# A seventh weight slot in a fused state-space, attention and mixture-of-LoRA kernel

## The chip, the cores and the metric

The kernel runs on all 8 cores of one Trainium2 chip. Each core takes 2 of the 16 sequences and all the weights; the cores exchange nothing. The metric is the device time of the slowest core in microseconds. It was 226.63 us before the change, the median of three runs (226.36 to 226.78).

## The reference

Three stages, all in float32, on 16 sequences of 128 tokens and 1024 features. A state-space kernel (64 complex states per token) gives `h`. Attention with 32 heads of 32 features adds to it, and a feed-forward layer with routed low-rank parts adds to that:

```python
h = 2.0 * einsum('chn,hnl->chl', C * B * (exp(dtA) - 1) / A, exp(dtA * ell)).real
q, k, v = split(layernorm(h) @ w_qkv.T + b_qkv)
attn = softmax(where(causal, q @ k.T * scale + alibi, -1e9))
h = h + (attn @ v) @ w_out.T + b_out
x = layernorm(h)
w = softmax(top2(x @ gate_w.T))              # 2 of 8 experts
h = h + x @ base_w.T + base_b + 2.0 * sum_e w_e * (x @ lora_A[e].T) @ lora_B[e].T
```

## The kernel before

All engines run programs written out by hand, and semaphores join them. Every large matmul is done as three: weights and activations are each split into a high part (the value cast to the short float32 format of TensorE, `fp32r`) and a low part (the value less the high part), and high times high, low times high and high times low are added up in one PSUM bank.

The weights come as 20 units of 1 MB, each `[128, 2048]` float32. In order of number: 0 to 3 are the V projection (VA0, VA1, VB0, VB1), 4 Q0, 5 K0, 6 K1, 7 Q1, 8 K2, 9 Q2, 10 K3, 11 Q3, 12 to 15 the output projection (OA0, OB0, OA1, OB1), and 16 to 19 the feed-forward (FA0, FB0, FA1, FB1). A Q or K unit serves two of the eight groups of four heads, so unit 10 holds the pieces "K6" and "K7". A unit passes through three steps:

- SyncE (SP) loads it into the raw buffer of its slot (`load_unit`, L188); unit u goes to slot u mod `NSLOT`, 6 slots of 16 KB a partition. SP issues the loads strictly in order of units, each behind a wait on the projection that frees the slot (`FREED_BY`, L78). Unit 18, and 19 behind it, wait for `w_used`, which TensorE sends in the middle of the output projection; the two LoRA loads (0.5 MB each) are issued just ahead of 18.
- ScalarE (ACT) casts it to the high part (`weight_high`, L158, the cast itself L162).
- GpSimd (POOL) subtracts, in four pieces of 512 columns, and writes the low part over the raw one (`weight_low_pool`, L165, the pieces L170). Units 2, 4 and 19 are done by VectorE (DVE) in one instruction instead (`weight_low_dve`, L177).

Casts and splits of units 6 and up lie inside eight rounds, one for each group of heads. In round g TensorE does the first piece of `FILL[g]` (matmuls of the next projections), transposes the exponentiated scores of round g, does the second piece, the scores of round g+1 (L937), transposes the inverse sums (`sums_turned`, L954), does the third piece, and multiplies the probabilities with V (L964). The scores of g+1 wait for the copies of the transposed probabilities of g (`probs`, DVE, L1251). ACT does the exponentials of g (L1128), the high part of the attended values (L1134), the Q piece, the casts that `CAST_EARLY[g]` names, then waits for the transposed sums and copies them (L1166), and then does the casts of `CAST_LATE[g]`. So a late cast stands directly ahead of the exponentials of g+1. DVE inverts the sums and spreads them (L1243, L1245), copies the probabilities, finishes the attended values of g-1, and masks and biases the scores of g+1 (`score`, L1234), for which it needs the bias table of g+1. POOL makes one such table a round (L865) and then the low parts that `SPLIT_IN[g]` names.

Behind round 7 TensorE finishes the output projection (L982), transposes the normed rows (L993), and does the feed-forward (L1022): FA0, the logits and low-rank inputs (L1003), FB0, the transposes of sequence 1, FA1, FB1, all for sequence 0, then sequence 1 and the LoRA terms (L1039). Beside it ACT casts unit 18 after `leave_normed(0)` and unit 19 after `gate_exp(0)`, POOL adds the base bias (L872) and splits 18 between its two additions, and DVE normalises, computes the gates of sequence 0 (`gates`, L1330 to L1346), and then splits unit 19.

Of the kernel before, what the change touches and what calls it, by code (L numbers as in the profile page):

```python
# [17 lines left out]
P = 128  # L18
BATCH, SEQ, NSTATE, DM = 16, 128, 64, 1024
CB = BATCH // NCORES  # L20
TOK = CB * SEQ
DK = DM // P
NHEAD, HD = 32, 32
HG = P // HD
# [13 lines left out]
NCH = SEQ // SC  # L38
# [10 lines left out]
OH = DM // 2  # L49
UNITS = ["VA0", "VA1", "VB0", "VB1", "Q0", "K0", "K1", "Q1", "K2", "Q2", "K3", "Q3",  # L50
         "OA0", "OB0", "OA1", "OB1", "FA0", "FB0", "FA1", "FB1"]
UNIT_AT = {name: k for k, name in enumerate(UNITS)}
NU, NSLOT = len(UNITS), 6
FREE_SLOTS = 3
POOL_PIECE = 512
LOW_ON_POOL = [0, 1, 3, 5] + list(range(6, NU - 1))
LOW_ON_DVE = [u for u in range(NU) if u not in LOW_ON_POOL]


# [15 lines left out]
ACC = ["VA.0", "VB.0", "VA.1", "Q0", "K0", "Q1"] + [name for parts in FILL for part in parts for name, a, b in part if b == ALL3]  # L75
ACC_AT = {name: k for k, name in enumerate(ACC)}

FREED_BY = dict(zip(range(NSLOT, 3 * NSLOT), (name for name in ("VA.1", "VB.1", "K1", "Q3", "Q5", "Q7") for _ in range(2))))  # L78
SPLIT_IN = {0: (6, 7), 1: (8, 9), 2: (10,), 3: (11,), 4: (12,), 5: (13, 14), 6: (15,), 7: (16, 17)}

CAST_EARLY = {0: (7,), 1: (8,), 2: (10,), 3: (11,), 4: (12,), 5: (13,), 6: (15,), 7: (16,)}
CAST_LATE = {1: (9,), 5: (14,), 7: (17,)}

BASE, END = 16512, 229368

# [23 lines left out]
class Memory:  # L109


    def __init__(self, nc):
        R = Region(nc, BASE, END)
        self.ident, self.mean_w, self.swap = R("ident", [P, P]), R("mean_w", [P, P]), R("swap", [P, P])
        self.bias = R("biases", [P, 4 * DK])
        self.phase = R("phases", [P, 2])
        self.first = R("ln_first_reciprocal", [P, 2, P])
        self.steps, self.spare = R("steps", [P, NJ]), R("spare", [P, 1])
        self.h_at = R.at
        self.H = R("h", [P, DK, CB, SEQ])  # L120
        self.x_at = R.at
        self.XH, self.XL = R("x_high", [P, DK, TOK], F32R), R("x_low", [P, DK, TOK], F32R)
        at = R.at
        self.AH, self.AL = R("att_high", [P, DK, TOK], F32R), R("att_low", [P, DK, TOK], F32R)
        A = Region(nc, at, R.at)
        self.cen, self.sq = A("centred", [P, DK, CB, SEQ]), A("squares", [P, DK, CB, SEQ])
        self.raw, self.low, self.high = [], [], []
        self.s4_at = None
        for k in range(NSLOT):
            if k == FREE_SLOTS:  # L130
                self.s4_at = R.at
            S = Region(nc, R.at, END)
            self.raw.append(R(f"w_raw{k}", [P, UNIT]))
            self.low.append(S(f"w_low{k}", [P, UNIT], F32R))
            self.high.append(R(f"w_high{k}", [P, UNIT], F32R))
        self.h2 = R("ff_h2", [P, CB, DM])
        self.rest_at = R.at
# [20 lines left out]
def weight_high(nc, act, M, S, u):  # L158

    k = slot_of(u)  # L160
    act.wait_ge(S.w_in[k], 16 * (u // NSLOT + 1))
    nc.scalar.copy(M.high[k][:, :], M.raw[k][:, :]).then_inc(S.w_high, 1)  # L162


def weight_low_pool(nc, pool, M, S, u):  # L165
    k = slot_of(u)
    pool.wait_ge(S.w_high, u + 1)
    for n in range(0, UNIT, POOL_PIECE):
        piece = slice(n, n + POOL_PIECE)
        ins = nc.gpsimd.tensor_tensor(out=M.low[k][:, piece], in0=M.raw[k][:, piece], in1=M.high[k][:, piece].bitcast(F32), op=ALU.subtract)  # L170
    ins.then_inc(S.w_low_p, 1)


def weight_low_dve(nc, dve, M, S, u):
    k = slot_of(u)
    dve.wait_ge(S.w_high, u + 1)
    nc.vector.tensor_tensor(M.low[k][:, :], M.raw[k][:, :], M.high[k][:, :].bitcast(F32), ALU.subtract).then_inc(S.w_low_d, 1)  # L177


def wait_unit(pe, S, u):  # L180

    if u in LOW_ON_POOL:
        pe.wait_ge(S.w_low_p, LOW_ON_POOL.index(u) + 1)
    else:
# [3 lines left out]
def load_unit(sp, M, S, weights, u):  # L188
    sp.dma_start(M.raw[slot_of(u)][:, :], weights[u]).then_inc(S.w_in[slot_of(u)], 16)


def s4d_and_norm(nc, block, M, S, banks, pack, biases, weights):
# [8 lines left out]
    R = Region(nc, M.s4_at, END)  # L201
# [37 lines left out]
    parts, v_ready = sem("w_parts"), sem("v_ready")  # L239
    filled, freed, freed_odd = sem("filled"), sem("freed"), sem("freed_odd")  # L240
# [67 lines left out]
    @block.sync  # L308
    def _(sp):
        sp.dma_start(inp[:, 0:2, :], pack[:, 0:2, :]).then_inc(in_sem, 16)  # L310
        sp.dma_start(inp[:, 2:, :], pack[:, 2:, :]).then_inc(rest_in, 16)
        load_unit(sp, M, S, weights, 0)
        sp.dma_start(M.bias[:, :], biases).then_inc(S.bias_in, 16)
        for u_free in range(1, FREE_SLOTS):
            load_unit(sp, M, S, weights, u_free)

        sp.wait_ge(g_ready, 2)
        load_unit(sp, M, S, weights, FREE_SLOTS)

        sp.wait_ge(parts, NCH)  # L320
        sp.wait_ge(sined, NCH)
        for u_late in range(FREE_SLOTS + 1, NSLOT):
            load_unit(sp, M, S, weights, u_late)

    @block.gpsimd
    def _(pool):
# [392 lines left out]
def attention_and_ffn(nc, block, M, S, banks, weights, la_gate, lora_bt, base_b, out_b, out):  # L719
# [5 lines left out]
    sem = lambda name: nc.alloc_semaphore("at_" + name)  # L725
    R = Region(nc, M.rest_at, END)
    lb, la = R("ff_lora_b", [ER, DM]), R("ff_lora_a_gate", [P, DK, LG])
    qT, kT = R("at_qT", [P, NQ, TOK]), R("at_kT", [P, 2, TOK])
    y = R("ff_result", [P, CB, 2, OH])
    vn_at = R.at  # L730
    vn = R("at_v", [P, CB, DM])
    scores_at = R.at
    sc, pt = [R(f"at_scores{c}", [P, HG, SEQ]) for c in range(CB)], [R(f"at_probsT{c}", [P, HG, SEQ]) for c in range(CB)]
    nb = [R(f"at_alibi{k}", [P, HG, SEQ]) for k in range(2)]
    rT = R("at_inverse_sumsT", [P, TOK])
    mn, sm, ri = R("at_minima", [P, CB, HG]), R("at_sums", [P, CB, HG]), R("at_inverse_sums", [P, CB, HG])
    rx = R("at_inverse_sums_by_feature", [P, CB, HG, HD])
# [10 lines left out]
    pw, wa, wb = R("ff_pair_weights", [P, CB, 4]), R("ff_first", [P, CB, NE]), R("ff_second", [P, CB, NE])  # L748
    z = R("ff_z", [P, CB, ER])
    zh, zl = (R(f"ff_zT_{part}", [P, CB, SEQ], F32R) for part in ("high", "low"))  # L750
    xn = R("ff_normed", [P, CB, DM])
    xT = nc.alloc_sbuf_tensor_at("ff_normedT", [P, DK, TOK], F32, offset=vn_at)
    stt, tt, ts = nc.vector.scalar_tensor_tensor, nc.vector.tensor_tensor, nc.vector.tensor_scalar
    S_BANK, T_BANK, PV = (2, 3, 4, 5), (4, 5), 6
# [7 lines left out]
    filled, left = sem("acc_filled"), sem("acc_left")  # L762
# [49 lines left out]
    def _(sp):  # L812
# [5 lines left out]
        for u in range(NSLOT, NU):  # L818
# [3 lines left out]
            else:  # L822
                if u - 1 in FREED_BY:

# [9 lines left out]
    @block.gpsimd  # L834
    def _(pool):
        steps = [0]

        def link(ins):
            steps[0] += 1
            ins.then_inc(pool_chain, 1)  # L840
            pool.wait_ge(pool_chain, steps[0])

        pool.wait_ge(M.s4_filled, NCH)
        weight_low_pool(nc, pool, M, S, 5)

        link(nc.gpsimd.iota(iot[:, :], pattern=[[1, SEQ]], base=1 - SEQ, channel_multiplier=0))
        for h in range(HG):
            slope = float(np.float32(1.0) / np.float32(2.0) ** np.float32((h + 1) * 8.0 / NHEAD))
            ins = nc.gpsimd.tensor_scalar(nb[0][:, h, :], iot[:, :], slope / QK_SCALE, None, ALU.mult)
        link(ins)  # L850
        nc.gpsimd.affine_select(out=nb[0][:, :, :], in_=nb[0][:, :, :], compare_op=ALU.is_ge, fill=-1e30, base=0,
                                pattern=[[0, HG], [-1, SEQ]], channel_multiplier=1).then_inc(nb_ready, 1)
        link(nc.gpsimd.memset(tri[:, :, :], 1.0))
        nc.gpsimd.affine_select(out=tri[:, :, :], in_=tri[:, :, :], compare_op=ALU.is_gt, fill=0.0, base=0,
                                pattern=[[1, NE], [-1, NE]], channel_multiplier=0).then_inc(tri_made, 1)

        pool.wait_ge(late_in, 32)
        pool.wait_ge(M.h_turned, 2 * CB)
        nc.gpsimd.tensor_tensor(out=h2[:, :, :], in0=h2[:, :, :], in1=spread(ob[:, :], 1, CB), op=ALU.add).then_inc(h_ready, 1)
        for g in range(NG):  # L860
            if g + 1 < NG:
                pool.wait_ge(nb_ready, g + 1)
                if g >= 1:
                    pool.wait_ge(scored, 2 * g)
                nc.gpsimd.tensor_scalar(nb[(g + 1) % 2][:, :, :], nb[g % 2][:, :, :], 0.5, 1.0, ALU.mult, ALU.mult)\  # L865
                    .then_inc(nb_ready, 1)
            for u in SPLIT_IN.get(g, ()):
                if u in LOW_ON_POOL:
                    weight_low_pool(nc, pool, M, S, u)
        def add_base(c):  # L870
            pool.wait_ge(xn_ready, c + 1)
            nc.gpsimd.tensor_tensor(out=h2[:, c, :], in0=h2[:, c, :], in1=bb[:, :], op=ALU.add).then_inc(h2b, 1)  # L872

        add_base(0)
        weight_low_pool(nc, pool, M, S, 18)
        pool.wait_ge(z_ready, 1)
        add_base(1)

# [224 lines left out]
    def _(act):  # L1103
# [96 lines left out]
        root(0)  # L1200
        norm(0)
        leave_normed(0)
        weight_high(nc, act, M, S, 18)
        root(1)
        nc.scalar.activation(pw[:, 1, 3:4], M.bias[:, 0:1], ACT.Exp, scale=0.0)
        norm(1)
        gate_exp(0)
        weight_high(nc, act, M, S, 19)
        leave_normed(1)
        leave_z(0)  # L1210
        gate_exp(1)
# [3 lines left out]
    def _(dve):  # L1215
# [144 lines left out]
        normed_low(0)  # L1360
        normalise(1)
        gates(0)
        weight_low_dve(nc, dve, M, S, 19)
        normed_low(1)
        low_z(0)
        gates(1)
# [73 lines left out]
```

## Time and profile before

| | |
|---|---|
| median of three runs | 226.63 us (226.36 to 226.78) |
| the profiled execution | 226.62 us |
| its span on the slowest core (6) | 224.9 us; all cores 221.8 to 224.9 us |
| busy on core 6 | PE 189.6, PE weight load 161.9, DVE 148.9, ACT 140.5, POOL 140.3 us |
| granted TensorE clock, mean | 0.976 to 0.992 by core |
| read from HBM | 23.71 MB |

The span goes from the first to the last instruction of a core; the profiled execution took 1.7 us more than the longest span. Busy time is a sum over the instructions of an engine. Matmuls overlap, so PE is best read by the starts of its instructions: a 512-column matmul starts 0.23 us behind the one before it while nothing holds the engine up. An entry in square brackets at the end of a row of a timeline is the time that the engine sat idle before it, and what released it.

### The profile page before, as it was taken

What the parts mean: (1) busy time and instruction counts of PE and PEld (TensorE: products, weight loads), DVE (VectorE), ACT (ScalarE), POOL (GpSimd) and SP (SyncE); (2) the same over time, 40 slices, a digit from 0 to 9 for tenths busy, and PEclk for the clock granted to TensorE, in tenths of its full rate; (3) what the DMA queues carried; (4) which work ended last, traced back from release to release, by engine and by line L of the source; (5) the groups of instructions that cost most, each with busy time, mean ns of one, the idle gap of its engine ahead of it and who ended that gap; (6) DMA issues with size and microseconds to landing.
All of it is one profiled execution on the core that took longest, in us unless ns stands there. A gap on an engine that the chain in (4) does not pass through costs nothing. (4 is left out here: it accounts for less than half of the span.)

```text
span 224.9 us, 4398 instructions; the slowest of 8 cores (221.8 to 224.9 us)
## 1 busy us (share of the span) xinstructions
PE 189.6 (84%) x1583; PEld 161.9 (72%) x1583; DVE 148.9 (66%) x457; ACT 140.5 (62%) x335; POOL 140.3 (62%) x116
## 2 busy tenths in 40 slices
PE   0003951999999999999999899999989999988995
PEld 0001420889989888998899889989867788867895
DVE  4999999679868986015536577776566363893611
ACT  2399988589666495255585967876958705860000
POOL 2000006999999969998544997685997964565000
PEclk9999978599999999999999999999999999999999
DMA  7970005000029004490069893083089008300112
GB/s 153 289 227 1 0 0 187 3 0 3 0 80 281 19 0 103 133 310 17 3 205 251 287 255 130 0 252 124 4 238 316 16 0 245 128 3 0 54 42 93
DMA packets 4629, 25.04 MB, mean 111 GB/s; under 512 B 640, under 2 KB 1024, under 8 KB 2048
## 3 DMA queue, kind: packets, MB, share of 16 engines
q1 hardware_dynamic: 4608, 24.76, 36.0%
q8 instruction: 13, 0.21, 0.4%
q14 instruction: 8, 0.07, 0.1%
HBM read 23.71 MB, written 1.05 MB: 110 GB/s over the span
## 5 line engine op out<-in xcount | busy, mean ns | idle before, releaser
L170 POOL TENSOR_TENSOR w_low<-w_raw,w_high 128x512 fp32r<-128x512 f32 x68 | 92.0, 1387 | 24.5 <-ACT w_high L162 24.5
L350 POOL TENSOR_TENSOR s_w<-s_g,s_e 128x512 f32<-128x512 f32 x16 | 23.1, 1474 | 33.0 <-ACT s_e L576 33.0
L162 ACT CAST w_high<-w_raw 128x2048 fp32r<-128x2048 f32 x20 | 37.9, 1901 | 4.9 <-DMA w_raw<-weights 4.9
L918 PE MATMUL banks<-x_high,w_low 128*128 128x256 f32 x128 | 33.0, 294 | 0.0
L918 PE MATMUL banks<-x_high,w_high 128*128 128x256 f32 x128 | 31.4, 282 | 0.0
L684 PEld LDWEIGHTS banks<-s_w,s_v 128*64 128x64 f32 x384 | 22.8, 211 | 7.6 <-issue 6.2
L1128 ACT ACTIVATE at_scores<-at_scores,at_minima 128x128 f32<-128x128 f32 x64 | 24.8, 390 | 5.2 <-DVE at_minima L1234 5.2
L684 PE MATMUL banks<-s_w,s_v 128*64 128x64 f32 x384 | 23.5, 288 | 5.3 <-POOL s_w L350 5.0
L918 PEld LDWEIGHTS banks<-x_high,w_low 128*128 128x128 f32 x128 | 24.3, 190 | 1.4 <-issue 1.2
L654 PE MATMUL banks<-mean_w 128*128 128x512 f32 x14 | 7.7, 714 | 20.7 <-DVE s_e L451 20.7
L918 PEld LDWEIGHTS banks<-x_high,w_high 128*128 128x128 f32 x128 | 24.4, 191 | 0.1
L654 PEld LDWEIGHTS banks<-mean_w 128*128 128x128 f32 x14 | 3.2, 239 | 24.4 <-issue 24.4
L918 PE MATMUL banks<-x_low,w_high 128*128 128x256 f32 x128 | 17.9, 282 | 0.0
L918 PEld LDWEIGHTS banks<-x_low,w_high 128*128 128x128 f32 x128 | 16.4, 191 | 0.0
L1234 DVE CUSTOM_DVE_ANT_0 at_scores<-banks,at_alibi 128x128 f32<-128x128 f32 x64 | 14.2, 286 | 2.9 <-issue 2.9
L1022 PE MATMUL banks<-w_high,x_low 128*128 128x512 f32 (+1 forms) x40 | 14.2, 355 | 1.7 <-DVE w_low L177 1.3
L1022 PE MATMUL banks<-w_high,x_high 128*128 128x512 f32 (+1 forms) x40 | 13.9, 348 | 0.0
L1022 PE MATMUL banks<-w_low,x_high 128*128 128x512 f32 (+1 forms) x40 | 13.9, 347 | 0.0
L614 ACT ACTIVATE s_decay<-s_r 128x128 f32<-128x128 f32 x64 | 12.9, 292 | 0.0
L1251 DVE COPY at_probsT<-banks 128x512 f32<-128x512 f32 x16 | 10.3, 682 | 3.5 <-PE banks L946 3.4
L1128 ACT ACTIVATION_READ_ACCUMULATOR at_scores<-at_scores,at_minima 128x1 f32 x64 | 12.0, 188 | 0.0
L1224 DVE TENSOR_SCALAR at_kT<-banks,biases 128x128 f32<-128x128 f32 x16 | 4.8, 343 | 10.2 <-PE banks L918 10.2
(205 smaller groups left out, 432.6 us busy)
## 6 DMA issues: line engine op xcount, KB each, us to landing
w_raw<-weights SPq DMA_DIRECT2D x20, 1024.0 KB, 9.8
out<-ff_result SPq DMA_DIRECT2D x3, 256.0 KB, 2.0
ff_lora_a_gate<-la_gate SPq DMA_DIRECT2D x1, 544.0 KB, 11.9
at_out_b<-out_b SPq DMA_DIRECT2D x1, 512.0 KB, 4.8
ff_base_b<-base_b SPq DMA_DIRECT2D x1, 512.0 KB, 6.1
ff_lora_b<-lora_bt SPq DMA_DIRECT2D x1, 512.0 KB, 13.1
s_pack<-pack SPq DMA_DIRECT2D x1, 448.0 KB, 4.3
out<-ff_result SPq DMA_DIRECT2D x2, 128.0 KB, 1.7
```

The costliest lines, as they stand in the source:

```text
L162: nc.scalar.copy(M.high[k][:, :], M.raw[k][:, :]).then_inc(S.w_high, 1)
L170: ins = nc.gpsimd.tensor_tensor(out=M.low[k][:, piece], in0=M.raw[k][:, piece], in1=M.high[k][:, piece].bitcast(F32), op=ALU.subtract)
L350: ins = ptt(out=w[k % NW][:, :, :, :], in0=spread(G[:, :, chunk(k)].rearrange("p c s -> p s c"), 3, NA), in1=spread(E[:, :, chunk(k)].rear ...
L614: ins = nc.scalar.activation(dec[:, b, :], sig[:, :], ACT.Exp, scale=float(b))
L654: nc.tensor.matmul(banks[:, 3, :], M.mean_w[:, :], spread(M.mean_w[:, :], 1, 4), start=True, stop=True)
L684: ins = nc.tensor.matmul(out_at(k)[e * NB:(e + 1) * NB, q, :, :], V[k % NV][:, :, 2 * q + e], spread(cols_w, 1, 2), start=(n == 0), stop=( ...
L918: ins = nc.tensor.matmul(*operands, start=(m == 0), stop=(m == ALL3 - 1))
L1022: ins = nc.tensor.matmul(banks[:, bank, 0:b - a], x[:, d, tok(c)], w[:, d % (DK // 2) * OH + a:d % (DK // 2) * OH + b], start=(d == 0 and ...
L1128: ins = nc.scalar.activation(sc[c][:, h, :], sc[c][:, h, :], ACT.Exp, scale=-1.0, bias=mn[:, c, h:h + 1], accum_out=sm[:, c, h:h + 1])
L1224: ins = ts(by_sequence(kT[:, g % 2, :])[:, h, :, :], by_half(banks[:, ACC_AT[name] % 2, 0:TOK])[:, h, :, :], bias(BK, g), None, ALU.add)
L1234: ins = nc.vector.tensor_tensor_reduce(out=sc[c][:, h, :], in0=banks[:, S_BANK[h], tok(c)], in1=nb[g % 2][:, h, :], scale=-QK_SCALE, scala ...
L1251: nc.vector.tensor_copy(pt[c][:, :, :].rearrange("p (b h) q -> p b (h q)", b=2), banks[:, S_BANK[2 * c]:S_BANK[2 * c] + 2, TOK:2 * TOK]).t ...
```

## The change

`NSLOT` goes from 6 to 7. The new slot's memory comes from two overlays: the result tile `y` now lies on the high and low parts of the attended values, and the normed rows `xn` lie on the region of Q, K and the bias tables. Slot 6 is loaded with unit 6 at the end of the state-space stage. `FREED_BY` covers all units but 19; unit 19 alone waits for `w_used`, and the LoRA loads go ahead of it and behind 18. In the rounds unit 12 moves from an early cast in round 4 to a late cast in round 3, and every later unit moves one place forward. Late casts stand in rounds 1, 3, 5 and 7 where they stood in 1, 5 and 7. Unit 18 is cast and split in round 7; unit 19 takes the place of 18 behind it and is split by POOL.

```diff
-NU, NSLOT = len(UNITS), 6
+NU, NSLOT = len(UNITS), 7
-LOW_ON_POOL = [0, 1, 3, 5] + list(range(6, NU - 1))
+LOW_ON_POOL = [0, 1, 3, 5] + list(range(6, NU))
-FREED_BY = dict(zip(range(NSLOT, 3 * NSLOT), (name for name in ("VA.1", "VB.1", "K1", "Q3", "Q5", "Q7") for _ in range(2))))
-SPLIT_IN = {0: (6, 7), 1: (8, 9), 2: (10,), 3: (11,), 4: (12,), 5: (13, 14), 6: (15,), 7: (16, 17)}
-CAST_EARLY = {0: (7,), 1: (8,), 2: (10,), 3: (11,), 4: (12,), 5: (13,), 6: (15,), 7: (16,)}
-CAST_LATE = {1: (9,), 5: (14,), 7: (17,)}
+FREED_BY = dict(zip(range(NSLOT, NU - 1), ("VA.1", "VA.1", "VB.1", "VB.1", "Q1", "K1", "K3", "Q3", "K5", "Q5", "K7", "Q7")))
+SPLIT_IN = {0: (6, 7), 1: (8, 9), 2: (10,), 3: (11, 12), 4: (13,), 5: (14, 15), 6: (16,), 7: (17, 18)}
+CAST_EARLY = {0: (7,), 1: (8,), 2: (10,), 3: (11,), 4: (13,), 5: (14,), 6: (16,), 7: (17,)}
+CAST_LATE = {1: (9,), 3: (12,), 5: (15,), 7: (18,)}
...
-        for u_late in range(FREE_SLOTS + 1, NSLOT):
+        for u_late in range(FREE_SLOTS + 1, NSLOT - 1):
             load_unit(sp, M, S, weights, u_late)
+
+        sp.wait_ge(v_ready, NCH)
+        sp.wait_ge(filled, NCH)
+        load_unit(sp, M, S, weights, NSLOT - 1)
...
-    y = R("ff_result", [P, CB, 2, OH])
+    nb = [R(f"at_alibi{k}", [P, HG, SEQ]) for k in range(2)]
+    xn = Region(nc, scored_at, R.at)("ff_normed", [P, CB, DM])
+    y = Region(nc, M.att_at, M.att_at + 4 * DK * TOK * 2)("ff_result", [P, CB, 2, OH])
...
         add_base(0)
-        weight_low_pool(nc, pool, M, S, 18)
+        weight_low_pool(nc, pool, M, S, 19)
...
         leave_normed(0)
-        weight_high(nc, act, M, S, 18)
+        weight_high(nc, act, M, S, 19)
         root(1)
...
         gate_exp(0)
-        weight_high(nc, act, M, S, 19)
         leave_normed(1)
...
         gates(0)
-        weight_low_dve(nc, dve, M, S, 19)
         normed_low(1)
```

## Rows read from the trace of the kernel before

**Rows 1.** The chain of waits that ended last, core 6: start us, us, what.

```profile
200.92 2.21 DVE w_low L177
...
219.45 2.89 PE banks L1022 x24
```

**Rows 2.** The timeline of PE, core 6: start, us, line, operation [idle before].

```profile
197.51 1.03 PE L993 MATMUL banks<-ident,ff_normed 128*128 128x128 f32 x8
198.97 0.47 PE L1022 MATMUL banks<-w_high,x_low 128*128 128x512 f32 x1 [0.42 <-POOL w_low L170]
...
201.58 0.39 PE L1022 MATMUL banks<-w_high,x_high 128*128 128x512 f32 x1
203.27 0.47 PE L1022 MATMUL banks<-w_high,x_low 128*128 128x512 f32 x1 [1.29 <-DVE w_low L177]
...
206.10 0.28 PE L1046 MATMUL banks<-ident,ff_z 128*128 128x128 f32 x1
```

**Rows 3.** The timeline of PE, core 0: the start of FB1.

```profile
201.13 0.39 PE L1022 MATMUL banks<-w_high,x_high 128*128 128x512 f32 x1
202.77 0.47 PE L1022 MATMUL banks<-w_high,x_low 128*128 128x512 f32 x1 [1.25 <-DVE w_low L177]
```

**Rows 4.** Stretches of core 6: us, busy PE, PEld, DVE, ACT, POOL; clock; DMA.

```profile
121.03:130.31 9.28, 8.58 (x91) 7.79 (x90) 5.68 (x28) 7.58 (x22) 9.12 (x8) 1.00 0.90 283
130.31:138.69 8.38, 8.38 (x91) 7.80 (x90) 6.33 (x29) 6.50 (x21) 7.05 (x7) 1.00 0.76 226
138.69:147.08 8.39, 8.39 (x92) 7.81 (x91) 6.12 (x28) 6.21 (x21) 5.60 (x5) 1.00 0.02 4
155.47:164.61 9.14, 8.55 (x86) 7.37 (x85) 5.86 (x28) 7.85 (x22) 8.98 (x8) 1.00 0.09 27
```

**Rows 5.** The timeline of PE, core 3: scores of rounds 2 and 3.

```profile
119.77 0.73 PE L937 MATMUL banks<-at_kT,at_qT 32*128 32x128 f32 x16
128.91 0.73 PE L937 MATMUL banks<-at_kT,at_qT 32*128 32x128 f32 x16 [0.55 <-DVE at_probsT L1251]
```

**Rows 6.** The timeline of PE, core 0: scores of rounds 2 and 3.

```profile
121.24 0.73 PE L937 MATMUL banks<-at_kT,at_qT 32*128 32x128 f32 x16
130.51 0.73 PE L937 MATMUL banks<-at_kT,at_qT 32*128 32x128 f32 x16
```

**Rows 7.** The timeline of ACT, core 6.

```profile
123.18 1.91 ACT L162 CAST w_high<-w_raw 128x2048 fp32r<-128x2048 f32 x1 [0.64 <-DMA w_raw<-weights]
...
156.87 1.91 ACT L162 CAST w_high<-w_raw 128x2048 fp32r<-128x2048 f32 x1
...
191.76 1.91 ACT L162 CAST w_high<-w_raw 128x2048 fp32r<-128x2048 f32 x1 [1.82 <-DMA w_raw<-weights]
```

**Rows 8.** The timeline of DVE, core 6.

```profile
117.22 0.23 DVE L1245 COPY _inverse_sums_by_feature<-at_inverse_sums 128x128 f32<-128x128 f32 x1
...
162.11 1.16 DVE L1245 COPY _inverse_sums_by_feature<-at_inverse_sums 128x128 f32<-128x128 f32 x1
...
166.29 0.29 DVE L1234 CUSTOM_DVE_ANT_0 at_scores<-banks,at_alibi 128x128 f32<-128x128 f32 x1 [1.44 <-issue]
...
200.63 0.29 DVE L1346 SCALAR_TENSOR_TENSOR ff_z<-banks,ff_first 128x128 f32<-128x128 f32 x1
```

**Rows 9.** The timeline of POOL, core 6.

```profile
84.13 7.74 POOL L170 TENSOR_TENSOR w_low<-w_raw,w_high 128x512 fp32r<-128x512 f32 x4 [2.06 <-ACT w_high L162]
...
155.62 10.04 POOL L170 TENSOR_TENSOR w_low<-w_raw,w_high 128x512 fp32r<-128x512 f32 x8 [2.78 <-ACT w_high L162]
165.62 0.63 POOL L865 TENSOR_SCALAR at_alibi<-at_alibi 128x512 f32<-128x512 f32 x1
...
193.75 5.07 POOL L170 TENSOR_TENSOR w_low<-w_raw,w_high 128x512 fp32r<-128x512 f32 x4 [4.14 <-ACT w_high L162]
```

**Rows 10.** The cores: span, mean granted TensorE clock.

```profile
core 0: 224.4 us, clock 0.977
...
core 6: 224.9 us, clock 0.977
```

More of the change, by code:

```diff
@@ L124, in __init__ @@
         self.AH, self.AL = R("att_high", [P, DK, TOK], F32R), R("att_low", [P, DK, TOK], F32R)
+        self.att_at = at
         A = Region(nc, at, R.at)
@@ L727, in attention_and_ffn @@
     lb, la = R("ff_lora_b", [ER, DM]), R("ff_lora_a_gate", [P, DK, LG])
+    scored_at = R.at
     qT, kT = R("at_qT", [P, NQ, TOK]), R("at_kT", [P, 2, TOK])
-    y = R("ff_result", [P, CB, 2, OH])
+    nb = [R(f"at_alibi{k}", [P, HG, SEQ]) for k in range(2)]
+    xn = Region(nc, scored_at, R.at)("ff_normed", [P, CB, DM])
+    y = Region(nc, M.att_at, M.att_at + 4 * DK * TOK * 2)("ff_result", [P, CB, 2, OH])
     vn_at = R.at
@@ L733, in attention_and_ffn @@
     sc, pt = [R(f"at_scores{c}", [P, HG, SEQ]) for c in range(CB)], [R(f"at_probsT{c}", [P, HG, SEQ]) for c in range(CB)]
-    nb = [R(f"at_alibi{k}", [P, HG, SEQ]) for k in range(2)]
     rT = R("at_inverse_sumsT", [P, TOK])
@@ L750, in attention_and_ffn @@
     zh, zl = (R(f"ff_zT_{part}", [P, CB, SEQ], F32R) for part in ("high", "low"))
-    xn = R("ff_normed", [P, CB, DM])
     xT = nc.alloc_sbuf_tensor_at("ff_normedT", [P, DK, TOK], F32, offset=vn_at)
```

## Prediction

> **What bounds the kernel now.** I read the spans of the cores first, then the chain of waits, then the timeline of PE from the chain back, then the stretches of the eight rounds, and last ACT, DVE and POOL around each place where PE stood still. Core 6 is the slowest at 224.9 us and core 0 the next at 224.4 [rows 10]; both count, since a core that gains more than the other stops setting the time. From 203.27 us PE starts one matmul behind the other, and the chain's last large piece is PE's [rows 1, 2]. So a delay of PE anywhere behind the rounds is a delay of the end, and the working is a search for what moves PE's starts.
>
> The trace has three kinds of stall that the change touches. First, PE finishes the twelve matmuls of FA1 at 201.58 and starts FB1 at 203.27: the row names the low part of unit 19, which DVE does only behind its gates, from 200.92 on [rows 1, 2]. Twelve starts from 198.97 to 201.58 are eleven steps of 0.24 us, so FB1 could have started at 201.81, and 1.46 us are lost; FA1 itself stood 0.42 us for POOL's low part of unit 18. On core 0 only FB1 is late: 202.77 less 201.13 less 0.23 is 1.41 us [rows 3]. Second, a round takes 8.38 or 8.39 us from scores to scores, and 9.14 to 9.28 where the stretch holds a late cast (units 9 and 14) [rows 4]. Third, the cast of unit 9 waits 0.64 us for its load [rows 7].
>
> **The end, unit 19.** Its load now stands alone behind `w_used`, where 18 went first. In the trace unit 18, first of the pair, had landed by 191.76 [rows 7]; nothing stands ahead of 19 but the LoRA loads, issued some 20 us earlier. I take 191.76 for 19 too, the late bound. Its cast takes 1.91, so POOL can start at 193.7, as it did for 18, and ends at 198.82 after its 5.07 [rows 7, 9]. FB1 wants it at 201.8 less 0.42, which is 201.4: 2.6 us of room. The cast stands where 18's stood, ahead of root and norm of sequence 1, so these don't move later; the second cast of the tail, the wait of FA1 (18 is now split in round 7, where 17 was) and DVE's 2.2 us [rows 1] go. POOL still has 5.07 us between its two bias additions. The gain is what PE stood still: 0.42 + 1.46 = 1.88 us on core 6, 1.41 on core 0. What is late next would be the transpose of the gated inputs, at 206.10, earlier now by 1.9: its input `ff_z` is written at 200.63 plus 0.29 [rows 2, 8], so over 3 us remain. DVE loses work there, and everything behind 203.27 is PE's own order. Bounds of this term: 0 if 19 is as late as before (DVE's 2.2 us gone, but POOL's 5.07 in place), 1.9 if all is hidden.
>
> **Round 1, the earlier load.** Units 9 to 12 are now the ones issued in a burst where 8 to 11 were, so 9 is first. The 0.64 us go, but the round doesn't get them all. On core 3, where no load was late, the stretch still took 128.91 - 119.77 = 9.14 us [rows 5]; core 0 took 9.27 [rows 6], core 6 9.28 [rows 4]. So the gain is 0.13 to 0.14 us. The end points are 0 and 0.64; I take the difference to the undisturbed core because the same instructions ran.
>
> **Round 3, the new late cast.** Unit 12's cast goes from round 4, where it stood early, to the place ahead of the exponentials of round 4. ACT has other work of the same kind there in round 5: cast 156.87 to 158.78, then the exponentials [rows 7]. Queued behind it are those exponentials, the sums' inversion and copies on DVE, and the scores of the next round on PE. The stretch that held this cast took 9.14 against 8.39 without, 0.75 us more [rows 4], and core 3's 9.14 says the same of round 1 [rows 5]. Stretch 138.69 to 147.08 becomes such a one: plus 0.75. It has one more ingredient: POOL now runs two units in a row in round 3 (11 and 12), as it did in round 5 (10.04 us, 155.62 to 165.66 [rows 9]), and the second of DVE's copies of the inverse sums then took 1.16 us against 0.23 with POOL idle [rows 8]. The least that the cast can cost is 0, if ACT's lead absorbs it; the most I can read is the 0.89 between 9.28 and 8.39 [rows 4]. I take 0.75, the row of the same arrangement.
>
> The Trainium skill (SBUF — State Buffer, Who interferes with whom) says that DVE and GpSimd share a port pair as a lock, so that a copy in a two-port mode waits for the whole of the other's instruction. That speaks against putting a second unit on POOL in round 3. The trace agrees in the copy's 1.16 us against 0.23 [rows 8]. By the rule alone the copy could wait nearly one POOL piece, 10.04 / 8 = 1.26 us, or nothing, as the phases fall; the sum would then lie some half microsecond to either side, and the measured 9.14 is one such phase.
>
> **Round 4, the bias table.** POOL makes the table for round 5's scores behind the low part of 12, so the masking of scores comes late, as in round 7: table 165.62 to 166.25, masking from 166.29, with 1.44 us idle on DVE ahead of it [rows 8, 9]. The same happens behind round 1's pair, and there the next stretch took 8.38 us [rows 4]: it costs nothing. I take 0, bound 0 to 0.2. Round 4 has one cast less at its early place and one (13) in its stead, so it is otherwise unchanged.
>
> **Edits at nothing.** The load of unit 6 is issued some 20 us earlier; ACT no longer waits for it, but the cast's followers on PE had not waited. If that cover were gone it would cost what ACT gains, to the good. SP's new waits stand ahead of the bias loads, which wait for later events anyway. The overlays move addresses alone: results are written when the attended values have been read, normed rows when round 7's scores have. Units 13 to 18 are loaded at or before the times of their forerunners. If an overlay needed a wait it would show as idle DVE or ACT in the tail; there is none in the code.
>
> **The sum.** Core 6: 224.9 - 1.88 - 0.14 + 0.75 = 223.6. Core 0: 224.4 - 1.41 - 0.13 + 0.75 = 223.6. Both set the time; the change is -1.3 us of span. The profiled execution took 226.62 with a span of 224.9; it becomes 225.3, and since 226.62 is also the median of the runs shown (226.63), so does the median.
>
> **Rivals.**
> A. The late cast is free: ACT's exponentials are ahead far enough in round 4. For it: PE in rounds without late casts shows no idle time. Against: two late casts on two cores gave 9.14. Then 225.3 - 0.75 = 224.5.
> B. The change doesn't do what it says in the tail: `w_used` still gates unit 19, and POOL needs 5.07 where DVE needed 2.2. POOL has taken 7.74 us for a unit while DVE was splitting another [rows 9]. If 19's load lands 2.6 us later than 18's did, or its low part stretches by that, FB1 begins to wait; at 3.6 us PE has lost 1 us of its gain. Time 226.3, about no change. Against: the load is alone on its queue.
> C. On the other side: POOL becomes the bound of the middle rounds. Three rounds in a row then hold its work without a gap, and each table is queued behind it. If in round 3 the pair of 11 and 12 ran at the 7.74 of the slow row for one of them, 2.7 us over 5.0, the table and with it masking, exponentials and transposes of round 5 would come 2.7 us later, of which 0.6 fits into what round 3 showed to be free. The price is 2.1 us: 225.3 + 2.1 = 227.4. It decides once the table comes over 0.7 us later behind the scores than in round 7. Against: POOL's pair took 10.04 under the same DVE work [rows 9].
>
> **How the numbers follow.** The forecast, 225.3 (224.9 to 225.7), has 0.66; A 0.14; B 0.12; C 0.05; the rest is an unnamed 0.03. The range of 224.4 to 226.1 takes in A and leaves out B and C. A measurement of this kernel can't tell less than about 0.2% (0.45 us) from no change, so faster means under 226.2: the forecast, A, and a half of B, 0.86. Same is 0.08, slower 0.06, mostly C.
>
> **What would show it.** Right: no idle time ahead of FA1 and FB1 on any core; DVE without a low part in the tail; scores 3 to scores 4 near 8.4 us, scores 4 to scores 5 near 9.1, scores 2 to scores 3 at 9.14 on all cores, with PE waiting for the copies of probabilities. Wrong: scores 4 to scores 5 at 8.4 (A), FB1 waiting for POOL (B), or the transposes of round 5 waiting for exponentials (C). A new idle time of PE in the tail, behind 203, would break the sum at its base.

## The result, and the profile after

The changed kernel takes 225.39 us (median of eight runs, 225.24 to 225.93); the kernel before, in eight runs beside it, 226.31. The ratio is 0.996 with a 95% interval of 0.9947 to 0.9972, so 0.6 to 1.2 us faster. The forecast was 225.3, a gain of 1.3 us. The time lies beside it, but 0.3 us of that is the kernel before, whose first three runs had given 226.63; the gain itself is 0.9 us. That the two misses nearly cancel is luck. In some executions the cores of one die are granted a lower clock and the kernel takes 242 us or more; the ratios here leave these out.

The spans of all cores after the change:

```profile
core 0: 222.1 us, clock 0.991
core 1: 224.2 us, clock 0.977
core 2: 221.8 us, clock 0.985
core 3: 222.4 us, clock 0.992
core 4: 222.2 us, clock 0.985
core 5: 224.0 us, clock 0.977
core 6: 223.7 us, clock 0.977
core 7: 223.4 us, clock 0.977
```

The slowest core is another one, core 1, and what makes it slow lies ahead of the changed part: it comes to the scores of round 0 later than core 6 did before. The granted clock fits that. The stretch of 40 to 72 us on core 1 and, in the second fence, on core 0 of the changed kernel, columns as in [rows 4], the granted clock third from the end:

```profile
40.00:72.00 32.00, 30.90 (x425) 28.44 (x426) 24.90 (x35) 22.02 (x34) 31.69 (x25) 0.92 0.17 59
```

```profile
40.00:72.00 32.00, 30.70 (x405) 28.22 (x402) 27.15 (x36) 24.52 (x35) 31.69 (x25) 0.99 0.21 80
```

TensorE is busy for 30.9 and 30.7 of the 32 us, but core 1 was granted 0.92 of the clock and core 0 0.99. What makes the one core fall and the other not, no run here tells. The first scores of core 1 after, and in the second fence those of core 6 before (start, busy time, engine, line):

```profile
103.46 0.73 PE L943 MATMUL banks<-at_kT,at_qT 32*128 32x128 f32 x16
```

```profile
102.55 0.73 PE L937 MATMUL banks<-at_kT,at_qT 32*128 32x128 f32 x16
```

Over the profiles of this case, but for the one with half pieces below, the round 0 scores begin at 101.9 us on average with the old order of loads (24 cores, 101.0 to 103.0) and at 102.0 with seven slots (80 cores of ten profiles, 100.9 to 103.5), with a scatter of 0.7 to 0.8 us in each: the change makes no difference there that can be told. So the spans of two profiles are not to be subtracted. What the change did is read from the scores of round 0 on: 224.2 less 103.46 is 120.7 us on core 1 after, 224.9 less 102.55 is 122.35 on core 6 before.

The stretches of the changed kernel on core 1, from scores to scores, the last one to the first transposes of normed rows (columns as in [rows 4]):

```profile
121.96:131.10 9.14, 8.60 (x91) 7.82 (x91) 5.85 (x28) 7.86 (x22) 8.98 (x8) 1.00 0.98 305
131.10:139.49 8.39, 8.39 (x91) 7.81 (x91) 6.39 (x29) 6.12 (x20) 7.21 (x7) 1.00 0.45 191
139.49:148.64 9.15, 8.60 (x92) 7.82 (x91) 5.87 (x28) 7.85 (x22) 8.99 (x8) 1.00 0.51 155
148.64:157.02 8.38, 8.38 (x91) 7.80 (x91) 6.39 (x29) 6.12 (x20) 7.21 (x7) 1.00 0.20 85
157.02:166.17 9.15, 8.56 (x86) 7.37 (x85) 5.86 (x28) 7.86 (x22) 8.99 (x8) 1.00 0.44 136
166.17:188.73 22.56, 22.39 (x141) 17.36 (x142) 11.65 (x40) 12.23 (x27) 17.65 (x14) 1.00 0.34 119
```

Three rows of 9.14 or 9.15 where before there were two of 9.28 and 9.14 [rows 4], and 8.38 or 8.39 behind the first two: the third is the new late cast of round 3. PE waits for the copies of the probabilities there, as it did before [rows 5]; the scores that end the first stretch, core 1:

```profile
131.10 0.73 PE L943 MATMUL banks<-at_kT,at_qT 32*128 32x128 f32 x16 [0.54 <-DVE at_probsT L1256]
```

The tail, as the end of the chain of waits has it:

```profile
194.62 1.85 PE banks L1009 x16
196.47 2.74 PE banks L1028 x12
199.21 0.87 PE banks L999 x8
200.08 5.48 PE banks L1028 x24
```

FA1 and FB1 are one piece of 24 matmuls in 5.48 us. The low part of DVE that stood in the chain [rows 1] and both idle times of PE [rows 2] are gone. On all eight cores the part from the transposes of sequence 1 to the end now takes 25.1 to 25.2 us, where it had taken 25.7 to 27.4.

### The profile page after: what moved, and what is told of

Same layout as the page of the kernel before. It is cut to its first block and busy times, and to the rows that moved or that the text cites. A ratio compares the mean times of both kernels' runs of the same rounds, so it can differ in the third digit from the quotient of the medians.

```text
span 224.2 us, 4402 instructions; the slowest of 8 cores (221.8 to 224.2 us)
## 1 busy us (share of the span) xinstructions
PE 190.2 (85%) x1583; PEld 162.1 (72%) x1583; DVE 145.5 (65%) x456; ACT 140.4 (63%) x335; POOL 142.4 (63%) x120
## 5 line engine op out<-in xcount | busy, mean ns | idle before, releaser
L171 POOL TENSOR_TENSOR w_low<-w_raw,w_high 128x512 fp32r<-128x512 f32 x72 | 96.1, 1370 | 19.6 <-ACT w_high L163 19.6
```

## The experiments

**Undoing the round part.** Unit 12 goes back to round 4, and the tail is kept: 18 is cast behind the LoRA cast.

```diff
-SPLIT_IN = {..., 3: (11, 12), 4: (13,), 5: (14, 15), 6: (16,), 7: (17, 18)}
+SPLIT_IN = {..., 3: (11,), 4: (12,), 5: (13, 14), 6: (15,), 7: (16, 17)}
...
-CAST_LATE = {1: (9,), 3: (12,), 5: (15,), 7: (18,)}
+CAST_LATE = {1: (9,), 5: (14,), 7: (17,)}
...
+        weight_low_pool(nc, pool, M, S, 18)
         add_base(0)
...
+        weight_high(nc, act, M, S, 18)
```

> Seven slots and the changed tail, but in the rounds the units stand where they stood before (12 early in round 4, 17 late in round 7), and unit 18 is cast in the pause of ACT behind the cast of the LoRA weights. Theory S (a cast ahead of the exponentials costs 0.75 us in the next stretch, and the tail gains what PE stood still): scores 4 to scores 5 goes back to 8.39, the others stay, the tail stays at 25.2; 0.75 us less than the changed kernel, 224.6. Rival (the 0.75 in round 3 is paid anyway later, since POOL ends its list at the same time): the stretch is 8.39 but another grows, and the time stays at 225.4.

Measured: 0.9941 of the kernel before (0.9923 to 0.9958), 225.08 us, where the changed kernel, in the same session, had 0.9967 and 225.63. The stretches of its slowest core:

```profile
121.92:131.07 9.15, 8.62 (x91) 7.81 (x91) 5.84 (x28) 7.89 (x22) 8.98 (x8) 1.00 0.99 312
131.07:139.45 8.38, 8.38 (x90) 7.80 (x90) 6.39 (x29) 6.11 (x20) 7.21 (x7) 1.00 0.50 199
139.45:147.84 8.39, 8.39 (x91) 7.80 (x91) 6.16 (x28) 6.22 (x21) 5.63 (x5) 1.00 0.41 137
```

The third is back at 8.39 and nothing else grew, so the second unit of round 3 costs 0.76 us on this core. The time fell by about 0.6 us by the two ratios, where 0.75 was expected; the intervals of the ratios don't tell the two apart. The partner of the comparison:

> The changed kernel once more, as the partner of the three others. Both theories: 0.4% faster than before (about 225.4 us against 226.3); stretches from scores to scores of 9.15, 8.39, 9.14, 8.39, 9.15 us from round 2 on; about 25.2 us from the transposes of sequence 1 to the end on every core.

It came out so: the same stretches to 0.05 us on all cores, 25.15 to 25.23 us in the tail.

**Adding the round part alone** to the kernel before (`SPLIT_IN` 3: (11, 12), `CAST_LATE` 3: (12,), round 4 left empty).

> The kernel before with one edit: unit 12 cast late in round 3 in place of early in round 4, and split in round 3 behind 11. Both theories: scores 4 to scores 5 grows from 8.39 to 9.14, the rest of the rounds and the tail stay, 0.75 us slower than the kernel before.

Measured: 1.0037 (1.0018 to 1.0056), 227.45 us. Scores 4 to scores 5 took 9.14 or 9.15 on all eight cores, where they had taken 8.39. In both directions the step has the size of the forecast.

**The last unit on DVE.** Unit 19's low part goes back behind the gates; its load and cast stay early.

```diff
-LOW_ON_POOL = [0, 1, 3, 5] + list(range(6, NU))
+LOW_ON_POOL = [0, 1, 3, 5] + list(range(6, NU - 1))
...
-        weight_low_pool(nc, pool, M, S, 19)
...
         gates(0)
+        weight_low_dve(nc, dve, M, S, 19)
```

> The changed kernel, with unit 19's low part done by DVE behind the gates of sequence 0, as before the change; its load and cast stay at their new place. Theory S (DVE's place behind the gates made FB1 late): the low part starts at the end of the gates, FB1 waits 0.3 to 1.5 us again on each core, and the time is 0.5 to 1.5 us above the changed kernel. Rival L (the gain in the tail is the earlier load and cast of 19): FB1 doesn't wait, the time stays at 225.4.

Measured: 0.9969 (0.9954 to 0.9984), 225.76 us, no different from the changed kernel; FB1 waited for nothing on seven cores, and the tail was 25.2 us there (25.4 on core 2). So it wasn't the engine, and the time is the one that the rival had named: it held that the earlier load and cast of 19 is the gain. The rows say more. On core 6 of the kernel before, ACT had cast unit 19 long before DVE took it up behind the gates at 200.84:

```profile
196.44 1.89 ACT L162 CAST w_high<-w_raw 128x2048 fp32r<-128x2048 f32 x1
```

So the cast of 19 held nothing up there. DVE's rows of the gates, on core 6 of the kernel before (start, busy time, engine, line, operation, and in brackets the idle time ahead and what ended it):

```profile
194.97 0.17 DVE L1330 COPY ff_logits<-banks 128x8 f32<-128x8 f32 x1 [0.19 <-PE banks L1003]
...
196.35 1.31 DVE L1335 TENSOR_TENSOR ff_equal<-ff_logits 128x64 f32<-128x64 f32 x1
197.70 1.21 DVE L1336 TENSOR_TENSOR ff_equal<-ff_equal,ff_earlier 128x64 f32<-128x64 f32 x1
```

The same rows of the kernel with unit 19 on DVE, core 7:

```profile
196.40 0.17 DVE L1334 COPY ff_logits<-banks 128x8 f32<-128x8 f32 x1 [0.43 <-PE banks L1008]
...
197.02 0.22 DVE L1339 TENSOR_TENSOR ff_equal<-ff_logits 128x64 f32<-128x64 f32 x1
197.28 0.23 DVE L1340 TENSOR_TENSOR ff_equal<-ff_equal,ff_earlier 128x64 f32<-128x64 f32 x1
...
199.23 0.29 DVE L1350 SCALAR_TENSOR_TENSOR ff_z<-banks,ff_first 128x128 f32<-128x128 f32 x1
199.44 2.28 DVE L178 TENSOR_TENSOR w_low<-w_raw,w_high 128x2048 fp32r<-128x2048 f32 x1
```

With POOL idle the gates take 196.40 to 199.52, 3.1 us; before the change, with POOL splitting unit 18 from 193.75 to 198.82 [rows 9], they took from 194.97 to 200.92, 6.0 us [rows 8]. The two `ff_equal` alone lost 2.1 us, and each of them ended just behind a piece of POOL: the third piece ends at 193.75 + 3 x 1.27 = 197.56 and the fourth at 198.82, the operations at 197.66 and 198.91. FB1 had been late because a low part on POOL held up the gates, and the low part of 19 was queued behind them.

The changed kernel doesn't free the gates. POOL splits a unit beside them still, now 19, and they take 4.25 us on core 1, with one of these operations as slow as before:

```profile
197.18 1.31 DVE L1340 TENSOR_TENSOR ff_equal<-ff_logits 128x64 f32<-128x64 f32 x1
```

What it does is to let no weight wait behind them. The kernel of this run keeps 19 behind the gates, but leaves POOL idle beside them. Either was enough.

**Which half of a pair costs.** The changed kernel has three rounds with two units. Three kernels move the two things that such a pair makes late: the late cast on ACT, and the bias table on POOL.

First the casts of 9, 12 and 15 ahead of the copy of the sums (`CAST_EARLY` 1: (8, 9), 3: (11, 12), 5: (14, 15)):

> The changed kernel with the late casts of rounds 1, 3 and 5 (units 9, 12, 15) moved ahead of the copy of the turned inverse sums, right behind the early cast; POOL's work and its order are the same. Theory S (ACT's exponentials are held up): they start about 0.8 us earlier, the three stretches of 9.15 shrink to 8.4 to 8.7, and the time falls by 1.3 to 2.2 us to 223.2 to 224.1. Rival P (POOL's second unit is what costs: the copies of the inverse sums wait for its pieces, and the bias table is late): the stretches stay near 9.1 and the time near 225.4. A cost of its own: the copy of the sums comes 0.8 us later, and with it the multiplication with V, which had about that much room.

Second the tables alone. POOL makes the table of the round after the next between the two units (`table(n)`, not shown, makes the one of round n unless it is made already):

```diff
-            for u in SPLIT_IN.get(g, ()):
-                if u in LOW_ON_POOL:
-                    weight_low_pool(nc, pool, M, S, u)
+            table(g + 1)
+            for n, u in enumerate(SPLIT_IN.get(g, ())):
+                if n and g:
+                    table(g + 2)
+                weight_low_pool(nc, pool, M, S, u)
...
```

> The changed kernel with one edit: where a round has two units for POOL, the bias table of the round after the next is made between the two, not behind both. The late casts stay. Theory D (each pair delays a round twice over, by ACT's late cast in the stretch where it stands and by POOL's late table in the next, and the first hides the second): the stretches stay at 9.15, 8.39, 9.14, 8.39, 9.15, since the exponentials are already late by the cast; at most the 0.2 us in round 7 go: 225.2 to 225.4 by the first comparison. Rival P (the table alone is what costs): the 9.15 shrink, time 223.5 to 224.5.

Third both:

> Both edits: the late casts of rounds 1, 3 and 5 ahead of the copy of the sums, and the table of the round after the next between a pair's two units. Theory D: all stretches at 8.4 to 8.5 us and 22.3 to 22.6 from the last scores to the first transposes of normed rows, 2.0 us less than the changed kernel: 223.2 to 223.6. Rival A (something else took the gain of the first edit, for example the later copy of the sums): stretches of 8.8 and 8.95 stay as they were with the casts moved alone, time about 225.3.

| kernel | rounds 2 to 6, scores to scores, us | round 7 to the normed rows | ratio to before (95%) | median |
|---|---|---|---|---|
| changed | 9.14, 8.39, 9.15, 8.38, 9.15 | 22.56 | 0.9967 (0.9947 to 0.9987) | 225.63 |
| casts moved | 8.38, 8.79, 8.44, 8.94, 8.43 | 23.48 | 0.9963 (0.9945 to 0.9981) | 225.57 |
| tables moved | 8.52, 8.38, 8.53, 8.39, 8.48 | 22.44 | 0.986 (0.9834 to 0.9886) | 223.51 |
| both moved | 8.39, 8.39, 8.38, 8.39, 8.35 | 22.45 | 0.9843 (0.9819 to 0.9868) | 223.07 |

The first two rows were measured in one session and the last two in another, each with runs of the kernel before beside them, so the ratios compare better than the medians.

The casts moved gave 0.3 us in the six stretches (66.46 for 66.77) in place of 1.3 to 2.2. The exponentials did start early, and the 9.14 became 8.38; but now the stretch behind each pair grew, since the exponentials of the round whose table is late came late: behind the second and third pair PE stood 0.29 and 0.43 us for them. My theory said that the first delay hides the second, and that was so. It also said that the tables moved alone would give nothing, and there it fell: it is 2.4 us faster than the changed kernel by the ratios (2.1 us by the medians), and its six stretches sum to 64.74 us where those had 66.77. That is the rival's time, but not for the rival's reason: it had the late table as what costs, and in the changed kernel no stretch behind a pair was longer than 8.39. It was the stretches with the pair that shrank. Core 3 with the tables moved, scores 2 to scores 5:

```profile
121.52:130.04 8.52, 8.52 (x91) 7.78 (x90) 5.23 (x28) 7.47 (x22) 8.36 (x8) 1.00 0.99 316
130.04:138.42 8.38, 8.38 (x91) 7.79 (x90) 6.32 (x29) 6.51 (x21) 7.86 (x7) 1.00 0.57 208
138.42:146.95 8.53, 8.53 (x92) 7.79 (x91) 5.24 (x28) 7.49 (x22) 8.36 (x8) 1.00 0.41 133
```

The rows around the second copy of the inverse sums show why. DVE in the changed kernel, core 1:

```profile
128.39 0.18 DVE L1248 RECIPROCAL at_inverse_sums<-at_sums 128x4 f32<-128x4 f32 x1 [1.10 <-ACT at_scores L1134]
128.60 1.16 DVE L1250 COPY _inverse_sums_by_feature<-at_inverse_sums 128x128 f32<-128x128 f32 x1
129.68 1.27 DVE L1256 COPY at_probsT<-banks 128x512 f32<-128x512 f32 x2
```

POOL in the changed kernel, core 1, in the same stretch:

```profile
122.12 10.03 POOL L171 TENSOR_TENSOR w_low<-w_raw,w_high 128x512 fp32r<-128x512 f32 x8 [6.07 <-ACT w_high L163]
132.12 0.62 POOL L871 TENSOR_SCALAR at_alibi<-at_alibi 128x512 f32<-128x512 f32 x1
```

DVE in the kernel with the tables moved, core 3:

```profile
127.95 0.18 DVE L1255 RECIPROCAL at_inverse_sums<-at_sums 128x4 f32<-128x4 f32 x1 [1.10 <-ACT at_scores L1141]
128.16 0.49 DVE L1257 COPY _inverse_sums_by_feature<-at_inverse_sums 128x128 f32<-128x128 f32 x1
```

POOL in that kernel, core 3:

```profile
121.68 5.03 POOL L171 TENSOR_TENSOR w_low<-w_raw,w_high 128x512 fp32r<-128x512 f32 x4 [6.04 <-ACT w_high L163]
126.66 0.66 POOL L874 TENSOR_SCALAR at_alibi<-at_alibi 128x512 f32<-128x512 f32 x1
127.29 10.03 POOL L171 TENSOR_TENSOR w_low<-w_raw,w_high 128x512 fp32r<-128x512 f32 x8
```

Both cores do the same up to the copy, whose start lies 6.64 us behind the scores of the round on both (128.60 - 121.96, 128.16 - 121.52). In the changed kernel it falls right behind the start of a piece of POOL (eight in 10.03 us, 1.25 each, so one ends at 122.12 + 6 x 1.254 = 129.64), and the copy ends at 129.76. With the table of 0.6 us in between, the pieces are shifted by half of one (127.29 + 1.254 = 128.54) and the copy is through at 128.65. The table's new place mattered twice: it was no longer late, and it moved POOL out of phase.

That wait costs only where the late cast has used up the time ahead of it. With the casts moved and the tables left behind, core 7, both copies of the inverse sums of this round waited for POOL's pieces, and the stretch took 8.38 us all the same:

```profile
125.70 1.06 DVE L1250 COPY _inverse_sums_by_feature<-at_inverse_sums 128x128 f32<-128x128 f32 x1
...
126.95 1.04 DVE L1250 COPY _inverse_sums_by_feature<-at_inverse_sums 128x128 f32<-128x128 f32 x1
```

They start 4.22 and 5.47 us behind the scores of the round there, in place of 5.10 and 6.64 with the late cast. So the 0.75 us need both, the cast that makes the copies late and the piece that they then wait for.

**The phase by itself.** To tell the two apart, POOL gets 0.55 us of idle work between a pair's units, and the tables stay behind:

```diff
-            for u in SPLIT_IN.get(g, ()):
+            for n, u in enumerate(SPLIT_IN.get(g, ())):
+                if n and g:
+                    for _ in range(2):
+                        link(nc.gpsimd.iota(iot[:, :], pattern=[[1, SEQ]], base=1 - SEQ, channel_multiplier=0))
```

> The changed kernel, with about 0.55 us of idle work for POOL (two small index patterns written again) between the two units of a pair; the tables stay behind the pair, and come 0.55 us later still. Theory F (what a pair costs is the phase: the second copy of the inverse sums on DVE waits for the end of the POOL piece that runs, and in the changed kernel that end lies 1.1 us behind the copy's start): the pieces now end 0.6 us sooner behind the copy's start, as they do with the tables made early; the stretches of 9.15 fall to 8.5 to 8.7, the copy to about 0.5 us, and the time to 223.6 to 224.2, though POOL does more. Rival P (the late table is what costs): more lateness, so 9.15 or more, time 225.5 to 227.

Measured: 1.0024 (1.0003 to 1.0045), 227.12 us. Two stretches of core 6, scores 2 to scores 4:

```profile
121.72:130.25 8.53, 8.53 (x91) 7.78 (x91) 5.37 (x28) 7.48 (x22) 8.21 (x9) 1.00 0.99 316
130.25:139.50 9.25, 8.64 (x91) 7.81 (x91) 6.08 (x29) 6.17 (x21) 8.42 (x8) 1.00 0.46 179
```

POOL's two small operations of this kernel and core, the idle work and the table:

```profile
126.87 0.53 POOL L876 IOTA at_iota<- 128x128 int32 x2
132.48 0.61 POOL L871 TENSOR_SCALAR at_alibi<-at_alibi 128x512 f32<-128x512 f32 x1
```

And what PE of this kernel and core waited for:

```profile
137.43 0.63 PE L955 MATMUL banks<-ident,at_scores 128*128 128x128 f32 x4 [0.59 <-ACT at_scores L1137]
```

The first stretch fell to 8.53, as with the tables moved: with the late cast in place the phase alone takes 0.61 of the 0.75 us away, by adding work. But the next rose from 8.39 to 9.25, since the table comes later and PE no longer does. The time, expected at 223.6 to 224.2, was missed by 3 us, because the expectation left that second delay at nothing. Over the six stretches this kernel takes 1.64 us more than the changed one, and by the ratios 1.3 us more in time.

Half pieces (`POOL_PIECE = 256`) were to bound the wait in another way:

> The changed kernel with the low parts in eight pieces of 256 columns where it had four of 512. Theory F: a copy waits for half a piece's time at most, about 0.65 us, so the stretches of 9.15 fall to 8.5 to 8.75; POOL pays for the greater count of instructions, perhaps 0.1 us each, which makes a pair 0.8 us longer and the tables later. Time 223.7 to 225.2. Rival P: stretches of 9.15 or more.

Measured: 1.0402 (1.0348 to 1.0456), 236.0 us. The pieces:

```profile
L171 POOL TENSOR_TENSOR w_low<-w_raw,w_high x144: 715/737/2789, 62.8 to 206.7; 128x256 fp32r<-128x256 f32 x144
```

The stretches with a pair did fall, to 8.5 to 8.8 us. But a half piece takes 0.74 us and not half of the 1.25, so POOL is later with everything: the scores of round 0 begin at 103.1 to 109.0 us in place of 101.1 to 103.5, and the stretches behind the pairs take up to 11.2 us.

**Fewer pairs.** With seven slots, unit 7 can be cast ahead of round 0 and 8 in it, so that of the rounds up to 6 only round 5 holds a pair (13, 14, both cast early); 18 is cast in ACT's pause behind the LoRA cast. First with the table behind the pair, then between its units (the lines added to the lists of the changed kernel):

```diff
...
+SPLIT_IN = {0: (6, 7, 8), 1: (9,), 2: (10,), 3: (11,), 4: (12,), 5: (13, 14), 6: (15,), 7: (16, 17)}
+CAST_EARLY = {0: (8,), 1: (9,), 2: (10,), 3: (11,), 4: (12,), 5: (13, 14), 6: (15,), 7: (16,)}
+CAST_LATE = {7: (17,)}
...
```

> Seven slots used otherwise: unit 7 is cast ahead of round 0, 8 in round 0, so that rounds 1 to 4 and 6 hold one unit each; 13 and 14 are both cast early in round 5; 17 late in round 7; 18 in ACT's pause behind the LoRA cast. The tables stay behind the units. Theory D: stretches of 8.4 throughout, but the table of round 7 comes late and costs 0.9 us in the last part (23.5 in place of 22.6): together 1.3 us less than the changed kernel, 224.1. Rival A: units cast so early wait for their loads (8 lands at about 104 us, 9 at 119) and the stretches of rounds 0 and 1 grow by what the load is late, some 0.4 us.

> The same with the table of round 7 made between units 13 and 14. Theory D: 0.9 us less again, 2.1 to 2.3 us less than the changed kernel, 223.1 to 223.4, faster than both kernels. Rival A: as with the tables behind the units, 224.1.

Measured: 224.11 us, 0.989 (0.9867 to 0.9913), and 223.09 us, 0.9846 (0.982 to 0.987). All stretches from round 2 on were 8.34 to 8.39, and the last part 23.31 us in the first, 22.43 in the second: the late table of round 7 is the difference. This kernel and the one with both edits reach the same time by two ways; both beat the changed kernel and the one before by 1.1% and 1.6%.

**How late the tail was before.** The forecast's largest term came from two cores of one profile.

> The kernel before once more, for a second profile of all cores. The part from the transposes of sequence 1 to the end was 25.7 to 27.4 us by core in the first profile, against 25.2 after the change; if the forecast's 1.4 to 1.9 us for the slow cores was read from unusually late cores, most cores of this profile lie at 25.7 to 26.4, and the gain of the tail is about 0.5 to 1.2 us.

Its tails were 25.7 to 26.8 us. Over the 24 cores of three profiles with the old tail (the two of the kernel before and the one with unit 12 added) the mean is 26.2 us, against 25.17 for the eight cores after. So the mean core gained 1.07 us. In the second profile of the kernel before the slowest core, core 5, had 26.0, and could have gained 0.8; core 6 of the first profile had 27.39 and could gain 2.2.

These 24 cores fall into two halves, by the load of unit 18, the first of two issued together. On twelve it landed up to 5.9 us behind its issue, ACT cast it 2.6 us behind the first transposes of normed rows, and the tail was 25.7 to 25.9 us. On the other twelve it landed 6.1 to 7.8 us behind its issue. The cast came up to 2.0 us later, the gates took 4.5 to 6.0 us in place of 4.3, and the tail was 26.0 to 27.4 us. Core 6 is of these: its cast of 18 waited 1.82 us for the load, until 191.76 [rows 7]. Core 1 of the same profile is of the first half; its cast of 18, and its start of FB1:

```profile
188.41 1.95 ACT L162 CAST w_high<-w_raw 128x2048 fp32r<-128x2048 f32 x1
```

```profile
200.21 0.47 PE L1022 MATMUL banks<-w_high,x_low 128*128 128x512 f32 x1 [0.31 <-DVE w_low L177]
```

In the changed kernel the one load issued at this place landed 4.7 to 6.0 us behind its issue on all 16 cores of two profiles. So 0.5 to 0.7 us of the tail is what every core gains, and the rest, up to 2.2 us in all, is had by cores on which the load of 18 had been late. That a load alone is never so late is read from these cores; no run changes the loads and nothing else.

## Why the prediction was right, point by point

- **The tail.** Right that both idle times of PE would go and that nothing new would appear behind them; mis-sized in the term. The forecast took 1.88 us from core 6 and 1.41 from core 0. The mean over three profiles is 1.07, and which core is slow is settled before the rounds, where the change does nothing. Both were cores with a late load of unit 18. On core 6 the tail was even 2.2 us longer than after, since FA1 lost more than the 0.42 us of its row: it starts 1.46 us behind the transposes [rows 2], and 0.79 on core 1 after. With 1.07 in the sum the change is -1.07 - 0.1 + 0.75 = -0.4 for a mean core. In nineteen runs of the kernel before and eleven of the changed one, measured in one session, the span of the mean core went from 223.1 to 222.6 us, 0.5 less, and that of the slowest from 224.7 to 223.95, 0.75 less. The slowest core gains more than the mean one, as it often has a late tail, and less than the forecast's 1.3, as it doesn't always.
- **What had made it late.** The forecast put no weight on POOL's low part of 18 running beside the gates, nor on how late the load of 18 had come. The first held the low part of 19 up on every core, and the second decided by how much. The move of 19 to POOL, which it weighed as a risk with 2.6 us of room, is worth nothing beyond what the other cure gives. The load of 19 was early, as forecast: ACT cast it at 191.34 on core 1 without waiting.
- **Round 1, the load.** 9.28 went to 9.14, as forecast. Core 2, which the forecast doesn't show, had 10.04 us there, with two casts waiting for their loads, and came to 9.16.
- **Round 3, the late cast.** 0.75 us as forecast, shown by taking it away (0.76) and by adding it (0.75). Its reason was only half read. The forecast put ACT's delay first and the copy's 1.16 us beside it, as one more ingredient. It takes both: with the cast late and the copy at 0.49 us, 0.14 of the 0.75 is left (8.53 against 8.39); with the cast early nothing is left, though the copies still take 1.06 and 1.04 us.
- **Round 4, the late table.** Nothing, as forecast, but it isn't free: it is hidden under the loss of the stretch ahead, and comes to 0.4 us when the casts move and to 0.86 when POOL is shifted.
- **Rivals.** A (the late cast is free) and B (FB1 still waits) didn't occur. C's mechanism, the table queued behind POOL's pair, is the one that came up in the experiments. Its price was less than C's 2.1 us: where the table came 0.7 us later behind the scores than in the changed kernel (casts moved) it was 0.4, and at 1.2 us later (POOL shifted) 0.86.
- **The Trainium skill** (SBUF — State Buffer, Who interferes with whom) holds that where DVE and GpSimd contend, one of them waits for the whole instruction of the other. The forecast gave it a sentence and let the measured 9.14 decide. The trace agrees, more closely than I used it: the second copy ended 0.1 us behind the end of a POOL piece in the changed kernel and in the one with the tables moved. By that rule the wait in the 0.75 us was a matter of phase, and could be had back.

## What to carry to other kernels

A cost that repeats to 0.01 or 0.02 us on every core can still be a phase: look where each start falls between the other engine's instructions. Where two delays lie one behind the other, the first hides the second, so an edit that removes one is judged by the stretch behind it too, and both have to go. And the gain of the slowest core has to be read from more than one profile, because the slowest core changes, and with it how late its loads were.

## What was not expected of the hardware

Some of DVE's two-input operations of 64 columns took 1.2 to 1.3 us beside POOL's low parts and 0.22 without them, six times their own length, while others in the same chain took 0.21; a 256-column piece on POOL took 0.74 us where 512 columns took 1.25. Idle work of 0.55 us on POOL made a stretch 0.61 us shorter.
